# Q and K strips filled in interleaved rows from SBUF, in two halves of the planes, in a fused attention and mixture-of-experts kernel

## The chip, the cores and the metric

The kernel runs on one core of one Trainium2 chip. The metric is device time in microseconds (us) of one launch. Three runs of the kernel before gave 945.32, 946.5 and 951.3 us, so the median is 946.5 us. One more execution was profiled; its time stands in the table below.

## The reference

The input x holds 32 sequences of 256 tokens with 128 features. What is computed:

```python
xn = _layernorm(x)
x = x + attn(xn) + ffn(xn)

# attn: 16 heads of 8
q = (xn @ Wq + bq)
k = ((xn @ Wk + bk) @ Wl + bl)
v = ((xn @ Wv + bv) @ Wl + bl)
attn = softmax(einsum('bhqd,bhkd->bhqk', q, k) * scale)
out = einsum('bhqk,bhkd->bhqd', attn, v) @ Wo + bo

# ffn: 8 experts of 512, the two best of each token
logits = (xn @ gate_w + gate_b) / TEMP
gate_probs = softmax(where(top-2 of logits, logits, -inf))
h = gelu(einsum('bsd,edf->bsef', xn, w1) + b1)
out = einsum('bse,bsed->bsd', gate_probs, einsum('bsef,efd->bsed', h, w2) + b2)
out = layernorm(out) * ln_g + ln_b
```

## The kernel before, in words

**Blocks and halves.** The 8192 tokens are worked in 16 blocks of 512 (two sequences). The 16 heads of a block stand in four planes g (`PL`) of four heads j. A block has 16 units (two heads of one sequence), numbered so that units 0 to 7 lie in planes 0 and 1 and units 8 to 15 in planes 2 and 3. Each block has two halves:

- The *max half* has seven steps (`STEPS`). TensorE computes scores for the row maximum (L1380, `max_scores`), DVE reduces them (L1016), and between them the tiles of the expert layer run. A tile is 256 sorted tokens of one expert: ACT copies the turned tokens (L706), TensorE multiplies them with the first weights (L1452, "up"), ACT applies gelu (L721), TensorE multiplies with the second weights (L1465, "down"), DVE adds the bias (L1030). There are 85 tiles, dealt to the blocks by `SHARE`. Six of the units of the next block's maximum are done early, in the soft half before.
- The *soft half* computes the scores once more with the maximum as one more row of the product (L1406), ACT takes the exponential (L728, 16 units), TensorE multiplies with V (L1419). Beside it Q, K and V of block b + 2 are made: `split_q(b + 2)` at unit 6 and `split_k(b + 2)` at unit 9 on DVE (L987 and L996, first instructions at L991 and L1000).

**Strips.** float32 products are done with the high and the low part of Q and K. DVE leaves them in `q_hl` and `k_hl` (128 partitions, the two parts beside each other). The score product wants them as strips: `Qs` and `Ks`, 32 partitions for each j, of which 24 hold (high, high, low) of Q against (high, low, high) of K, and one more holds the maximum against −1. In the kernel before the strips go through device memory. SP stores the splits in three transfers of 256 KB for each of Q and K at the end of the soft half (`store_q`, `store_k`, L354). ACT loads them in steps 1 to 4 of the next max half, a Q and a K strip of 192 KB in each step (`load_qk`, L681). The maximum goes from `mT` to memory and back (`store_m` L374, `load_m` L379) in two sides of two planes each; the second side's load is the last that SP does in the max half.

**Weights of the tiles.** `load_w(q)` (L329) brings the 322 KB record of the tile's expert into one of four buffers (`WB`). SP issues it in `after_tile(q - 4)` (L342), as soon as that tile's output is ready (`y_done`), behind the store of that output (L345) and the load of a later tile's tokens `xg` (L338). 

**What sets the order.** Nothing schedules the kernel: each engine's program is written out by hand and runs in that order, and semaphores alone tie them together. SP's queue carries the stores, `xg` and `w_buf`; ACT's queue carries the strips, between ACT's own work; POOL's queue carries the indirect sends and gathers. At the start ACT waits for the first K (`load_first_k`, L686), then issues `clear_first`, which zeroes `xs_dram`, and only then may POOL send tokens there (L542).

## Time and profile before

| what | value |
|---|---|
| median of three runs | 946.5 us (945.32 to 951.3) |
| profiled execution, time | 942.74 us |
| profiled execution, span | 941.0 us |
| granted TensorE clock, mean | 0.91 of full speed |
| TensorE busy | 809.3 us (86%) |
| VectorE (DVE) busy | 624.5 us (66%) |
| ScalarE (ACT) busy | 493.5 us (52%) |

The span is the time from the first to the last record of the profiled execution; what lies around it is 1.7 us. Busy times are sums over instructions, so they tell how full an engine is on average and not which of them holds the others up at a given place. The granted clock says what share of 2.4 GHz TensorE was given; 0.5 is its lower level, 1.2 GHz.

### The profile page before, as it was taken

Reading aid. Unit: us, or ns where it says so; the run is one execution under the profiler, and the core shown is the slowest. Engines: PE = TensorE matmul, PEld = TensorE weight load, DVE = VectorE, ACT = ScalarE, POOL = GpSimd, SP = SyncE. Lnnn points to the kernel's source line nnn. Section 1 sums busy time; section 2 is a strip of 40 time slices with the busy share of each in tenths; the row PEclk is TensorE's granted clock in tenths of the full one; section 3 lists DMA queues with packets and bytes.
Section 4 is the critical chain, followed back from the end, with each engine's and each line's share of the span. In section 5 each row is a group of like instructions: output and inputs, shape, how many; then the busy total and the mean of one; then the engine's idle time right before and its main releaser. Section 6 shows DMA issues by size and latency. Waiting matters only on the chain.

```text
span 941.0 us, 19766 instructions
## 1 busy us (share of the span) xinstructions
PE 809.3 (86%) x7149; PEld 583.5 (62%) x7149; DVE 624.5 (66%) x1238; ACT 493.5 (52%) x800; POOL 363.3 (39%) x368
## 2 busy tenths in 40 slices
PE   5678889888999899989989998998999999976874
PEld 4654675755857567675757666585775857554433
DVE  7875646866567655566656665664668877786683
ACT  4315557355665555636565564646556565632463
POOL 3274110056476002754505010103627072426754
PEclk9558999979999899999999999999999999995577
DMA  5779964846646457585655648375674857552122
GB/s 169 234 219 290 284 197 160 259 139 173 177 150 181 135 141 202 148 225 171 176 154 160 191 126 205 108 181 148 189 217 126 243 178 178 165 125 74 45 51 89
DMA packets 109822, 159.49 MB, mean 169 GB/s; under 512 B 20016, under 2 KB 60592, under 8 KB 109728
## 3 DMA queue, kind: packets, MB, share of 16 engines
q1 hardware_dynamic: 83120, 106.42, 39.3%
q10 hardware_dynamic: 18416, 35.02, 13.6%
q0 software_dynamic: 8192, 16.79, 6.3%
q8 instruction: 59, 0.97, 0.4%
q14 instruction: 35, 0.29, 0.1%
HBM read 94.87 MB, written 65.36 MB: 170 GB/s over the span
## 4 chain that ended last, share of the span: by engine, by line
PE 51%; DVE 18%; issue 13%; DMA 6%; POOL 5%; ACT 3%; SPq 2%; ACTq 1%; POOLq 0%; DVEq 0%
PE ab_ps L1465 14%; PE c_ps L1452 13%; PE ab_ps L1419 7%; DVE mx L1016 6%; POOL xs_dram L542 5%; PE s_ps L1406 3%; PE s_ps L1380 2%; PE ab_ps L1262 2%; DVE o_sb L1038 2%; DMA xs_dram<-prob 2%; PE ab_ps L1429 1%; PE ab_ps L1264 1%; PE ab_ps L1263 1%; PE ab_ps L1369 1%; PE c_ps L1380 1%
## 5 line engine op out<-in xcount | busy, mean ns | idle before, releaser
L728 ACT ACTIVATE prob<-s_ps 128x1024 f32<-128x1024 f32 x251 | 248.6, 1024 | 145.0 <-PE s_ps L1406 144.9
L1016 DVE TENSOR_REDUCE mx<-s_ps 128x4 f32<-128x1024 f32 x160 | 187.6, 1215 | 41.0 <-PE s_ps L1380 40.9
L721 ACT ACTIVATE h<-c_ps,w_buf 128x256 f32<-128x256 f32 x340 | 136.5, 471 | 148.5 <-PE c_ps L1452 148.3
L1452 PE MATMUL c_ps<-xgT,w_buf 128*128 128x256 f32 x680 | 168.7, 392 | 28.0 <-issue 15.8
L1465 PE MATMUL ab_ps<-w_all,h 128*128 x1360 | 176.3, 285 | 10.5 <-DVE mT L1024 5.6
L1465 PEld LDWEIGHTS ab_ps<-w_all,h 128*128 128x128 f32 x1360 | 164.6, 198 | 18.3 <-issue 16.4
L1452 PEld LDWEIGHTS c_ps<-xgT,w_buf 128*128 128x128 f32 x680 | 125.1, 194 | 50.6 <-issue 21.9
L1419 PE MATMUL ab_ps<-prob,V 128*16 128x256 f32 x2048 | 148.0, 410 | 8.1 <-ACT prob L728 3.9
L542 POOL DMA_INDIRECT xs_dram<-xn,dest x128 | 123.9, 968 | 53.7 <-issue 37.6
L558 POOL DMA_INDIRECT yg<-y_dram,dest x128 | 122.8, 959 | 42.6 <-issue 37.2
L570 POOL TENSOR_TENSOR num<-num,rden 128x512 f32<-128x512 f32 x15 | 19.1, 1271 | 292.4 <-DMA rden<-r_dram 292.4
L1016 DVE TENSOR_REDUCE mx<-c_ps 128x4 f32<-128x1024 f32 x96 | 117.1, 1220 | 9.5 <-PE c_ps L1380 9.2
L1406 PE MATMUL s_ps<-Qs,Ks 25*128 25x256 f32 x1004 | 113.9, 343 | 8.0 <-ACT prob L728 5.8
L1406 PEld LDWEIGHTS s_ps<-Qs,Ks 25*128 25x128 f32 x1004 | 72.6, 199 | 69.2 <-issue 39.7
L1419 PEld LDWEIGHTS ab_ps<-prob,V 128*16 128x16 f32 x2048 | 48.8, 100 | 62.5 <-issue 17.6
L1038 DVE COPY o_sb<-ab_ps 128x512 f32<-128x512 f32 x60 | 41.1, 685 | 59.6 <-PE ab_ps L1419 54.4
L1380 PE MATMUL c_ps<-Ks,Qs 24*128 24x256 f32 x384 | 52.6, 355 | 20.1 <-DVE mx L1016 20.1
L1030 DVE TENSOR_TENSOR ysb<-ab_ps,w_buf 128x256 f32<-128x256 f32 x85 | 35.0, 412 | 52.4 <-PE ab_ps L1465 52.3
L1380 PE MATMUL s_ps<-Ks,Qs 24*128 24x256 f32 x640 | 49.4, 351 | 11.8 <-DVE mx L1016 11.8
L1380 PEld LDWEIGHTS s_ps<-Ks,Qs 24*128 24x128 f32 x640 | 30.1, 200 | 38.2 <-issue 22.4
L1380 PEld LDWEIGHTS c_ps<-Ks,Qs 24*128 24x128 f32 x384 | 31.7, 203 | 26.6 <-DVE mx L1016 26.5
L581 POOL TENSOR_TENSOR fin<-fin,lng_bc 128x512 f32<-128x512 f32 x16 | 20.6, 1287 | 67.3 <-DVE fin L1121 67.3
(172 smaller groups left out, 864.9 us busy)
## 6 DMA issues: line engine op xcount, KB each, us to landing
w_buf<-wrec SPq DMA_DIRECT2D x85, 322.0 KB, 4.7
q_dram<-q_hl SPq DMA_DIRECT2D x48, 256.0 KB
k_dram<-k_hl SPq DMA_DIRECT2D x48, 256.0 KB, 2.7
Ks<-k_dram ACTq DMA_DIRECT2D x64, 192.0 KB
Qs<-q_dram ACTq DMA_DIRECT2D x60, 192.0 KB
xg<-xs_dram SPq DMA_DIRECT2D x85, 128.0 KB, 4.2
y_dram<-ysb SPq DMA_DIRECT2D x85, 128.0 KB
xs_dram<-yg ACTq DMA_DIRECT2D x10, 512.0 KB, 6.9
```

The source lines that it names most:

```text
L542: nc.gpsimd.indirect_dma_start(xs_dram[SLOTS[g]], bass.IndirectOffsetOnAxis(ap=dest[:, t, k:k + 1], axis=0), xn[:, t, :], None).then_inc(s ...
L558: nc.gpsimd.indirect_dma_start(yg[:, c % YG, t, k, :], None, y_dram[g], bass.IndirectOffsetOnAxis(ap=dest[:, c * T + t, k:k + 1], axis=0)) ...
L721: nc.scalar.activation(h[:, q % 2, c, :], c_ps[:, c // 2, c % 2 * TS:(c % 2 + 1) * TS], ACT.Gelu, bias=w_buf[:, q % WB, B1 + c:B1 + c + 1] ...
L728: nc.scalar.activation(prob[:, n % PSLOTS], soft_banks(b, n), ACT.Exp, scale=SCALE).then_inc(exp_done, 1)
L1016: nc.vector.tensor_reduce(mx[:, 2 * s:2 * s + 2, 4 * g + j:4 * g + j + 2].rearrange("p u j -> p j u"), banks.rearrange("p j (u k) -> p j u ...
L1030: nc.vector.tensor_tensor(ysb[:, q % YB, :, :], b_ps[:, 0:TS].rearrange("p (u d) -> p u d", u=2), w_buf[:, q % WB, B2:REC].unsqueeze(1).br ...
L1038: nc.vector.tensor_copy(o_sb[:, g, :], a_ps).then_inc(o_out, 1)
L1380: last = nc.tensor.matmul(banks[:, d, u * SEQ:(u + 1) * SEQ], Qs[rows, b % 2, g, s * SEQ + u * P:s * SEQ + (u + 1) * P], Ks[rows, b % 2, g ...
L1406: last = nc.tensor.matmul(soft_banks(b, n)[:, d, u * SEQ:(u + 1) * SEQ], Ks[rows, b % 2, g, s * SEQ + u * P:s * SEQ + (u + 1) * P], Qs[row ...
L1419: last = nc.tensor.matmul(a_ps[rows, s * SEQ:(s + 1) * SEQ], V1[:, b % 2, 2 * s + u, 4 * j + g, :], prob[:, (2 * m + j // 2) % PSLOTS, j % ...
L1452: last = nc.tensor.matmul(c_ps[:, c // 2, c % 2 * TS:(c % 2 + 1) * TS], w_buf[:, q % WB, c * P:(c + 1) * P], xgT[:, q % 2, :], start=True, ...
L1465: last = nc.tensor.matmul(b_ps[:, u * P:(u + 1) * P], h[:, q % 2, c, u * P:(u + 1) * P], w2_all[:, bass.ds(expert, 1), c, :].rearrange("p ...
```

## The change

The strips are laid out in another order of rows and are filled from SBUF. Row 4r + c of a strip holds element r of part c (c = 0, 1, 2); the rows with c = 3 are zero but for row 31, which holds the maximum against −1. Both strips are zeroed there once, by two transfers of 512 KB. The columns of the Q and K weights are permuted on DVE so that partitions 0 to 63 of `q_hl` and `k_hl` hold planes 0 and 1, and partitions 64 to 127 planes 2 and 3 (the "upper half"). One transfer then moves one part c of one half of the planes: from 64 partitions to every fourth partition of the strips, 128 KB. There are three for each half of Q and of K.

The lower halves go in steps 1 to 3 of the max half before the block: Q on ACT's queue, K on SP's. The upper halves of blocks 2 to 14 (`UPPER_LATE`) go on SP's queue at the start of the soft half, behind the last tile's `after_tile`. For blocks 0, 1 and 15 both halves go together. The stores to `q_dram`, `k_dram` and `m_dram` are gone; the maximum goes from `mT` to row 31 in one transfer of 16 KB. `split_q` and `split_k` of block b + 2 now wait until the transfers of block b + 1 have read `q_hl` and `k_hl`, where before they waited for the stores. The score products take 31 rows (maximum) and 32 rows (soft) where they took 24 and 25. TensorE waits for the lower halves ahead of a block's first unit, and for the upper halves ahead of its first unit of planes 2 and 3. The biases bq and blp, permuted too, come in four pieces each.

```diff
+UPPER_LATE = range(2, NB - 1)
...
-        W_FIRST, W_SMALL = 16 * 9, 16 * 7
+        W_FIRST, W_SMALL = 16 * 15, 16 * 7
-        STRIPS = 16 * 8
+        STRIPS = 16 * 3
...
-            def store_hl(strips, t, src, stored):
-                for c in range(3):
-                    sp.dma_start(strips[:, 8 * c:8 * c + 8, :, :].rearrange("j r g n -> (r g) j n"),
-                                 t[:, src[c], :].bitcast(F32)).then_inc(stored, 16)
...
+        def strips_of(t, side, c, i):
+            return t[c:P:4, side, i * PL // 2:(i + 1) * PL // 2, :].bitcast(F32)
+
+        def rows_of(t, c, i):
+            return t[i * P // 2:(i + 1) * P // 2, c, :].bitcast(F32)
...
+            def load_k(b, c, i):
+                if c == 0:
+                    sp.wait_ge(k_split, 2 * b + 2)
+                    if b >= 2:
+                        sp.wait_ge(soft_scored, UNITS * (b - 1))
+                sp.dma_start(strips_of(Ks, b % 2, c, i), rows_of(k_hl, (0, 1, 0)[c], i)).then_inc(k_in[i], 16)
+
+            def load_upper_q(b, c):
+                if c == 0:
+                    sp.wait_ge(q_split, 2 * b + 2)
+                    sp.wait_ge(soft_scored, UNITS * (b - 1))
+                sp.dma_start(strips_of(Qs, b % 2, c, 1), rows_of(q_hl, (0, 0, 1)[c], 1)).then_inc(q_in[1], 16)
...
                 for i in range(1, STEPS):
...
-                            store_m(b, side)
+                            load_m(b, side)
...
-                    if i == MT_STEPS[0] + 1:
-                        load_m(b, 0)
+                    if STRIPS_AT <= i < STRIPS_AT + 3:
+                        load_k(b + 1, i - STRIPS_AT, 0)
+                        if b + 1 not in UPPER_LATE:
+                            load_k(b + 1, i - STRIPS_AT, 1)
...
             def soft_half(b):
                 qs = tiles_of(b)
                 if len(qs) and b != LAST - 1:
                     after_tile(qs[-1])
+                if b + 1 in UPPER_LATE:
+                    for c in range(3):
+                        load_upper_q(b + 1, c)
+                    for c in range(3):
+                        load_k(b + 1, c, 1)
...
-                if b + 2 < NB:
-                    store_q(b + 2)
-                    store_k(b + 2)
...
+            sp.wait_ge(zeroed[0], 1)
+            for t in (Qs, Ks):
+                sp.dma_start(t[3:P:4, :, :, :].rearrange("x a g n -> x (a g n)").bitcast(F32), zero_src[0]).then_inc(zero_in, 16)
...
-            def load_qk(b, j):
-                if j == 0:
-                    act.wait_ge(q_stored, 48 * b + 48)
-                    act.wait_ge(k_stored, 48 * b + 48)
...
+            def load_q(b, c, i):
+                if c == 0:
+                    act.wait_ge(q_split, 2 * b + 2)
...
-            load_first_k()
+            for i in range(2):
+                for c in range(3):
+                    load_q(0, c, i)
             clear_first()
...
             def split_q(b):
                 dve.wait_ge(q_ps_ready, b + 1)
                 if b > 0:
-                    dve.wait_ge(q_stored, 48 * b)
+                    for i in range(2):
+                        dve.wait_ge(q_in[i], STRIPS * b)
...
                 if n == max_order(b)[0]:
-                    pe.wait_ge(qk_loaded, STRIPS * (b + 1))
+                    pe.wait_ge(zero_in, 32)
+                    pe.wait_ge(q_in[0], STRIPS * (b + 1))
+                    pe.wait_ge(k_in[0], STRIPS * (b + 1))
+                if n == next(m for m in max_order(b) if m >= UNITS // 2):
+                    pe.wait_ge(q_in[1], STRIPS * (b + 1))
+                    pe.wait_ge(k_in[1], STRIPS * (b + 1))
...
-                        rows = slice(32 * (j + d), 32 * (j + d) + 24)
+                        rows = slice(32 * (j + d), 32 * (j + d) + 31)
```

How the change moves instructions is shown at two places of block 9 that stand alike in blocks 2 to 13. The first is ACT's queue around steps 1 and 2 of the max half; "x4" counts alike rows, and the bracket names the semaphores waited for. Before:

```order
L706 COPY xgT<-ab_ps 128x256 [waits up_done,xg_ps_ready]
L681 DMA Qs<-q_dram 24x4x512 [waits soft_scored,k_stored,q_stored]
L681 DMA Ks<-k_dram 24x4x512
L721 ACTIVATE h<-c_ps,w_buf 128x256 [waits up_done,down_done,w_loaded1]
L721 ACTIVATE h<-c_ps,w_buf 128x256
L721 ACTIVATE h<-c_ps,w_buf 128x256 [waits up_done]
L721 ACTIVATE h<-c_ps,w_buf 128x256
L706 COPY xgT<-ab_ps 128x256 [waits up_done,xg_ps_ready]
L681 DMA Qs<-q_dram 24x4x512
L681 DMA Ks<-k_dram 24x4x512
```

After:

```order
L709 COPY xgT<-ab_ps 128x256 [waits up_done,xg_ps_ready]
L689 DMA Qs<-q_hl 32x2x512 [waits soft_scored,q_split]
L724 ACTIVATE h<-c_ps,w_buf 128x256 [waits up_done,down_done,w_loaded1]
L724 ACTIVATE h<-c_ps,w_buf 128x256
L724 ACTIVATE h<-c_ps,w_buf 128x256 [waits up_done]
L724 ACTIVATE h<-c_ps,w_buf 128x256
L709 COPY xgT<-ab_ps 128x256 [waits up_done,xg_ps_ready]
L689 DMA Qs<-q_hl 32x2x512
```

ACT issues one transfer in each of three steps where it issued two in each of four; the K transfers stand on SP's queue now. The second place is SP's queue around the start of the soft half. Before:

```order
L374 DMA m_dram<-mT 8x512 [waits mT_ready]
L379 DMA Qs<-m_dram 4x2x512 [waits m_stored1]
L345 DMA y_dram1<-ysb 128x256 [waits y_done]
L338 DMA xg<-xs_dram1 128x256 [waits xgT_ready,sent1]
L328 TENSOR_LOAD te [waits y_done,te_ready]
L329 DMA w_buf<-wrec 128x644
L354 DMA q_dram<-q_hl 32x4x512 [waits qk_loaded,q_split]
L354 DMA q_dram<-q_hl 32x4x512 x2
L354 DMA k_dram<-k_hl 32x4x512 [waits k_split]
L354 DMA k_dram<-k_hl 32x4x512 x2
L403 DMA xres<-in_x 128x2x256 [waits base_ready]
```

After:

```order
L384 DMA Qs<-mT 4x2x512 [waits mT_ready]
L361 DMA y_dram1<-ysb 128x256 [waits y_done]
L354 DMA xg<-xs_dram1 128x256 [waits xgT_ready,sent1]
L344 TENSOR_LOAD te [waits y_done,te_ready]
L345 DMA w_buf<-wrec 128x644
L379 DMA Qs<-q_hl 32x2x512 [waits soft_scored,q_split]
L379 DMA Qs<-q_hl 32x2x512 x2
L373 DMA Ks<-k_hl 32x2x512 [waits soft_scored,k_split]
L373 DMA Ks<-k_hl 32x2x512 x2
L407 DMA xres<-in_x 128x2x256 [waits base_ready]
```

The stores waited for the splits of block b + 2, made in this soft half; the upper halves in their place belong to block b + 1, whose splits are a half old, so they go out as soon as SP has issued the weights. The load of the second side of the maximum no longer stands behind a store.

## Rows read from the trace of the kernel before

**Rows 1.** The page: span, DMA busy tenths in 40 slices, the chain's engines.

```profile
span 941.0 us, 19766 instructions
...
DMA  5779964846646457585655648375674857552122
...
PE 51%; DVE 18%; issue 13%; DMA 6%; POOL 5%; ACT 3%; SPq 2%; ACTq 1%; POOLq 0%; DVEq 0%
```

**Rows 2.** TensorE's waits: waiter <- releaser: us in total, times, longest.

```profile
PE c_ps L1380 <- DVE mx L1016: 20.1, 30, 1.2
PE c_ps L1452 <- issue: 15.8, 14, 3.1
```

**Rows 3.** Timeline, blocks 9 and 12: start, us, engine, line, work [wait <- releaser].

```profile
569.25 0.35 SPq L329 DMA_DIRECT2D w_buf<-wrec  x1
...
572.47 0.37 ACT L706 COPY xgT<-ab_ps 128x256 f32<-128x256 f32 x1
...
577.34 3.18 PE L1452 MATMUL c_ps<-xgT,w_buf 128*128 128x256 f32 x7 [3.12 <-issue]
...
741.57 0.35 SPq L329 DMA_DIRECT2D w_buf<-wrec  x1
...
746.83 1.89 PE L1452 MATMUL c_ps<-xgT,w_buf 128*128 128x256 f32 x8
```

**Rows 4.** Windows: us, busy PE, PEld, DVE, ACT, POOL, clock, DMA share, GB/s.

```profile
514.00:529.00 15.00, 13.51 (x104) 11.00 (x102) 11.11 (x25) 6.83 (x15) 2.65 (x3) 1.00 0.97 263
529.00:553.00 24.00, 21.72 (x252) 13.47 (x250) 16.58 (x23) 15.45 (x17) 3.11 (x3) 1.00 0.44 142
734.00:750.00 16.00, 16.00 (x125) 13.76 (x123) 14.99 (x45) 7.90 (x20) 0.00 (x0) 1.00 0.99 264
```

**Rows 5.** The page's DMA queue of ACT: packets, MB, share of 16 engines.

```profile
q10 hardware_dynamic: 18416, 35.02, 13.6%
```

**Rows 6.** Timeline of block 4's end of the max half.

```profile
301.66 0.63 SPq L379 DMA_DIRECT2D Qs<-m_dram  x1
...
309.19 0.81 PE L1406 MATMUL s_ps<-Qs,Ks 25*128 25x256 f32 x8 [1.42 <-DMA Qs<-m_dram]
...
309.95 3.78 PE L1465 MATMUL ab_ps<-w_all,h 128*128 x16
```

**Rows 7.** Timeline of the start and of block 1's first tiles.

```profile
24.90 3.88 ACTq L686 DMA_DIRECT2D Ks<-k_dram  x4
...
44.30 1.21 POOL L542 DMA_INDIRECT xs_dram<-xn,dest  x1 [16.14 <-DMA xs_dram<-prob]
...
91.27 0.77 PE L1439 MATMUL ab_ps<-ident,xg 128*128 128x128 f32 x4 [1.07 <-DMA xg<-xs_dram]
...
92.77 3.68 PE L1452 MATMUL c_ps<-xgT,w_buf 128*128 128x256 f32 x8 [0.73 <-ACT xgT L712]
...
101.70 2.05 PE L1465 MATMUL ab_ps<-w_all,h 128*128 x16 [1.68 <-ACT xgT L706]
```

**Rows 8.** One line's instructions: ns min/median/max, and DMA to landing us.

```profile
L1380 PE MATMUL s_ps<-Ks,Qs x640: 271/379/579, 37.1 to 856.6; 24*128 24x256 f32 x160
...
L1452 PE MATMUL c_ps<-xgT,w_buf x680: 379/379/793, 92.8 to 834.6; 128*128 128x256 f32 x170
...
L1376 PEldq EVENT_SEMAPHORE  x16: 51/51/51, 36.3 to 851.8; - x16
```

**Rows 9.** Line 354 (stores of q_hl, k_hl): issue to landing.

```profile
DMA to landing us min/median/max: 2.4/2.7/6.2
```

**Rows 10.** Timeline of block 8's soft half: SP's queue and the split.

```profile
533.15 0.36 SPq L374 DMA_DIRECT2D m_dram<-mT  x1
...
536.79 0.56 SPq L379 DMA_DIRECT2D Qs<-m_dram  x1
...
539.34 0.35 SPq L329 DMA_DIRECT2D w_buf<-wrec  x1
...
541.79 0.75 DVE L991 TENSOR_SCALAR q_hl<-ab_ps,cols 128x512 fp32r<-128x512 f32 x1 [1.25 <-PE ab_ps L1264]
```

More of the change, by code:

```diff
@@ L415, in max_half @@
                     for side in range(2):
-                        store_m(0, side)
                         load_m(0, side)
@@ L672, in clear_piece @@
                               zero_src[1]).then_inc(cleared[1], 16)
-            def load_qk(b, j):
-                if j == 0:
-                    act.wait_ge(q_stored, 48 * b + 48)
-                    act.wait_ge(k_stored, 48 * b + 48)
+            def load_q(b, c, i):
+                if c == 0:
+                    act.wait_ge(q_split, 2 * b + 2)
                     if b >= 2:
                         act.wait_ge(soft_scored, UNITS * (b - 1))
-                for strips, src in ((Qs, q_dram), (Ks, k_dram)):
-                    act.dma_start(strips[32 * j:32 * j + 24, b % 2, :, :].bitcast(F32), src[j]).then_inc(qk_loaded, 16)
-            def load_first_k():
-                act.wait_ge(k_stored, 48)
-                for j in range(4):
-                    act.dma_start(Ks[32 * j:32 * j + 24, 0, :, :].bitcast(F32), k_dram[j]).then_inc(qk_loaded, 16)
+                act.dma_start(strips_of(Qs, b % 2, c, i), rows_of(q_hl, (0, 0, 1)[c], i)).then_inc(q_in[i], 16)
             def ln1_apply(b):
@@ L746, in max_half @@
                 if b == 0:
-                    for j in range(4):
-                        load_qk(1, j)
+                    for i in range(2):
+                        for c in range(3):
+                            load_q(1, c, i)
                     act.dma_start(wrec[:, :, 0:B1], w1).then_inc(wrec_stored, 16)
@@ L762, in max_half @@
                             take_xg(qs[i + 1])
-                    if 0 < b < LAST and STRIPS_AT <= i < STRIPS_AT + 4:
-                        load_qk(b + 1, i - STRIPS_AT)
+                    if 0 < b < LAST and STRIPS_AT <= i < STRIPS_AT + 3:
+                        load_q(b + 1, i - STRIPS_AT, 0)
+                        if b + 1 not in UPPER_LATE:
+                            load_q(b + 1, i - STRIPS_AT, 1)
             def soft_half(b):
@@ L791, in _ @@
             take_xTf(3)
-            load_first_k()
+            for i in range(2):
+                for c in range(3):
+                    load_q(0, c, i)
             clear_first()
@@ L827, in setup_b @@
                 nc.vector.tensor_copy(raw[:, 7, :], bv_col[:, :].broadcast_to((P, D))).then_inc(dve_const, 1)
-                nc.vector.tensor_copy(wq_hi[:, :], raw[:, 0, :]).then_inc(dve_const, 1)
+                for i in range(2):
+                    last = nc.vector.tensor_copy(by_strip(wq_hi[:, :], i), by_row(raw[:, 0, :], i))
+                last.then_inc(dve_const, 1)
                 dve.wait_ge(dve_const, 3)
-                nc.vector.tensor_tensor(wq_lo[:, :], raw[:, 0, :], wq_hi[:, :].bitcast(F32), ALU.subtract)
+                for i in range(2):
+                    nc.vector.tensor_tensor(by_strip(wq_lo[:, :], i), by_row(raw[:, 0, :], i), by_strip(wq_hi[:, :].bitcast(F32), i), ALU.subtract)
+                    nc.vector.tensor_copy(by_strip(raw[:, 10, :], i), by_row(raw[:, 4, :], i))
                 dve.wait_ge(setup_pe, 1)
@@ L989, in split_q @@
                 if b > 0:
-                    dve.wait_ge(q_stored, 48 * b)
+                    for i in range(2):
+                        dve.wait_ge(q_in[i], STRIPS * b)
                 nc.vector.tensor_scalar(q_hl[:, 0, :], b_ps, cols[:, 0:1], None, ALU.add).then_inc(q_split, 1)
@@ L998, in split_k @@
                 if b > 0:
-                    dve.wait_ge(k_stored, 48 * b)
+                    for i in range(2):
+                        dve.wait_ge(k_in[i], STRIPS * b)
                 nc.vector.tensor_scalar(k_hl[:, 0, :], b_ps, cols[:, 3:4], None, ALU.add).then_inc(k_split, 1)
@@ L1022, in take_mT @@
                 if b > 0:
-                    dve.wait_ge(m_stored[side], 16 * b)
+                    dve.wait_ge(m_loaded[side], 16 * b)
                 nc.vector.tensor_copy(mT[:, side, :], bank[0:H // 2, :]).then_inc(mT_ready, 1)
@@ L1053, in norm_o @@
                 if g == 0:
-                    dve.wait_ge(q_stored, 48 * NB)
+                    for i in range(2):
+                        dve.wait_ge(q_in[i], STRIPS * NB)
                 nc.vector.reciprocal(rec_t[:, g, :, :], ps[:, :, :, HD]).then_inc(o_step, 1)
@@ L1404, in soft_scores @@
                     for d in range(2):
-                        rows = slice(32 * (j + d), 32 * (j + d) + 25)
+                        rows = slice(32 * (j + d), 32 * (j + d) + 32)
                         last = nc.tensor.matmul(soft_banks(b, n)[:, d, u * SEQ:(u + 1) * SEQ],
```

61 lines of the change are left out of this document (23 added, 38 removed).

## The prediction

> **What bounds the kernel now.** I read the page first. Its chain of waits lies half on TensorE, while transfers hold only 6% of it, so the kernel is a TensorE kernel with DVE next [rows 1]. That would make a change of transfers worth little. But the DMA line of the 40 slices swings between 1 and 9 tenths [rows 1], and an average over such slices hides the full ones. So I went to the waits of TensorE. The reader is to see two groups there. One is DVE's maximum, 20.1 us in 30 pieces, none over 1.2 us: a partner that keeps pace. The other is the up product L1452, which waits 15.8 us in 14 pieces of up to 3.1 us for something that the profile calls "issue" [rows 2]. That word says only that no engine released it.
>
> The timeline of block 9 tells what did [rows 3]. The turned tokens were ready at 572.47 + 0.37 = 572.84, and nothing of TensorE stood before the product, yet it began at 577.34 after a wait of 3.12 us. What is left of its inputs is the tile's weights, issued at 569.25, that is 8.1 us before. In block 12 a tile has 746.83 − 741.57 = 5.3 us from issue to use, and waits for nothing. So the 322 KB of weights take between 5 and 8 us there. The waits of the group lie in the max halves of blocks 5 to 11, from step 3 on.
>
> Why so long is in the windows [rows 4]. In the max half of block 8 (514 to 529) the DMA engines are busy 0.97 of the time and move 263 GB/s; in the soft half behind it (529 to 553) 0.44 at 142 GB/s. The weights share a full system with strips, tokens and stores, and land in a queue of others' bytes. The strips of a max half are 8 transfers of 192 KB, 1.57 MB.
>
> **What the change removes there.** After it, six transfers of 128 KB run in the max half, 0.79 MB, and six in the soft half, where three stores of 256 KB for each of Q and K, 1.57 MB, stood before. So the max half loses 0.79 MB. What that is in time: ACT's queue, most of whose bytes are strips, moved 35.02 MB at 13.6% of 941 us, which is 128 us of all 16 engines, or 274 GB/s [rows 5]. 0.79 MB is then 2.9 us of a full DMA system in each max half. The strips were spread over four steps, so some 0.7 us of it a step is taken away, and this adds up over the steps, because in a full system each late transfer pushes the next. From step 3 on, two to three us of the backlog are gone: about as much as the longest wait, 3.1 us.
>
> I take three quarters of the 15.8 us, −12. It could be all of it, −16, and it could be nothing (the first rival below). Why not all: DVE was busy 14.99 of 16 us in the max half of block 12, where no weights were late and TensorE was busy all 16 [rows 4], so where the weights come in time DVE's maximum takes part of what was won. One of the late products was also followed by matmuls at the slower clock: the eight of L1452 take 1.89 us at full clock [rows 3], and seven of them here 3.18. I count −1 for all such places, between 0 and −2.
>
> **The start.** At 24.90 ACT, having waited for the first K to be stored, issues four strip loads of 3.88 us in all, and only behind them zeroes `xs_dram`; POOL's first send waits for that until 44.30, 16.14 us [rows 7]. After the change ACT waits for the split of Q alone and issues six transfers. The stores' landing, 2.4 us at the least [rows 9], drops out of this path. The sends form one long row of POOL's, so block 1's tiles begin earlier by as much. There TensorE waits 1.07 us for tokens (91.27), runs the first up product at the slower clock (3.68 us in place of 1.89), and waits 1.68 us (101.70) while ACT is late [rows 7]. ACT is late because it stands in its own queue with strip loads, of which it now issues three in place of eight. I count −1.07 − 1.68, and −0.9 for half of the slower clock's 1.8: −3.7. Bounds: 0, if the zeroing is late for another reason, and −4.5 with all of the clock. What is added there are two transfers of 512 KB of zeros, 3.8 us at the rate above, and six more small ones for the bias pieces. They lie beside the layer norms of the start; if the first maximum waits for half of it, +2, which is a bound.
>
> **Block 4.** The maximum's first side was issued at 301.66, and the soft scores waited for it until 309.19: 7.5 us for 16 KB, 1.42 us of it a stall, and the down product behind ran 3.78 us for sixteen where block 1's sixteen took 2.05 [rows 6, 7]. After the change no store stands before this load and the DMA system is less full. I count the wait and 1.0 of the 1.7 us: −2.4, bounds 0 and −3.2.
>
> **More rows in the products.** 24 rows become 31, and 25 become 32. The matmul of 24 rows has a median of 379 ns and that of 128 rows, with the same 256 columns, also 379 [rows 8]. So this costs 0; the bound from these rows is 0 on either side.
>
> **More waits.** An EVENT_SEMAPHORE of TensorE's queue takes 51 ns [rows 8]. Four more in each of 15 blocks are 3.1 us if none is hidden, 0 if all are; they stand in a queue that runs ahead of the products, and I take 1.
>
> **The new deadline.** `split_q(b + 2)` may not overwrite `q_hl` until the upper halves of block b + 1 have read it. Take block 8 [rows 10]. Before, SP stored the maximum at 533.15, stood until 536.79 for its landing, and only then went on to the tile store and to the weights at 539.34. That stand, 536.79 − 533.15 − 0.36 = 3.3 us, goes, so the weights go out at 536.1. Behind them come three Q transfers at up to 0.63 us each (that is what the maximum's load with its strided rows took, rows 6): the last issue ends at 538.4. Landing takes 2.7 us in the median of the stores of the same tiles [rows 9]: 541.1. The split began at 541.79. So it is in time, by 0.7 us. Behind a waiting split on DVE's queue stand the early maxima of the next block and the copies of the attention output, for which TensorE waits, so a late split is paid in full. For the blocks in which it is late now and then I take +1. The bounds are 0, and, with the longest landing of 6.2 us [rows 9] in every one of 13 blocks, 544.6 − 541.79 = 2.8 each, +36. K's three come behind Q's and have three units more. SP also issues one K transfer in each of steps 1 to 3 now. It stands behind that step's weights and ahead of the next tile's store, for whose output SP waits anyway, so I count 0. The bound is 0.63 us for each of the 14 late products, +8.8.
>
> **The sum.** −12 − 1 − 3.7 − 2.4 + 1 + 1 = −17.1 us. The profiled execution took 942.74 us, 3.8 under the median, so on its own scale that gives 925.6; on the median's, 946.5 − 17.1 = 929.4 us. I predict the latter, since the runs to come are medians.
>
> **The rivals.** *The weights are late anyway.* If a strip transfer from SBUF, out of 64 partitions into 32 spread ones, runs at half the rate, 0.79 MB takes the DMA system 5.7 us, as 1.57 MB do now; the max half stays full and the 13 us do not come. For it: nothing in this kernel moves SBUF to SBUF, so no row shows the rate. Against it: ACT's queue, mostly from 24 partitions' rows, reached 274 GB/s [rows 5], as much as the whole system in its full window [rows 4]. Left are −3.7 − 2.4 + 2 = −4.1: 942.4 us. Chance 0.16. The Trainium skill, page "SBUF — State Buffer", section "Door 1: The DMA port swizzle (why [64,N] ≈ [32,N])", says that a DMA's bandwidth goes by how many of the 16 SBUF ports its partitions reach, and that 64 contiguous partitions reach only 8, while every fourth partition reaches all; the sources here are 64 contiguous ones. By that rule the read side is halved and this rival, with its 942.4, is the outcome. The trace speaks against it, with the 274 GB/s of strips of 24 partitions in a row.
>
> *DVE takes half.* The weights come in time, but DVE is the next limit in most of the steps, as in block 12 [rows 4], and 7.9 of 15.8 us are won: −7.9 − 0.5 − 3.7 − 2.4 + 2 = −12.5, 934.0 us. For it speaks that DVE's waits are many and short [rows 2]; against it, that where the weights were late DVE was busy 11.11 of 15 us [rows 4], so it had room. Chance 0.11.
>
> *The split waits for its readers: slower.* The upper Q transfers land late in every soft half, since they are issued in one burst behind the weights, and `split_q` holds DVE. At 6.2 us of landing this is 36 us in 13 blocks, 929.4 + 35 = 964.4 us. It decides from 17.1/13 = 1.3 us a block, that is a landing of 4.7 us. For it: 6.2 does occur; against it: the soft half is 0.44 full [rows 4], and the stores' median of 2.7 was measured there. Chance 0.08, half of it under 956.
>
> **Chances and range.** The forecast has 0.65. A measurement of this kernel can tell about 1%, 937.0 and 956.0. Faster by over 1%: forecast and DVE, 0.76. Within 1%: late weights and half of the slow case, 0.20. Slower: 0.04. The range goes down to 916: all of the 16 us, 2 of clock, 4.5, 3.2, nothing added, give 946.5 − 25.7 = 920.8, and 5 more stand for a less full DMA system that also frees stalls on POOL and DVE, which I did not count. Up it holds the late weights at 942.4, so 943. The forecast's own range, its terms at their bounds but the rivals', is 921 to 936.
>
> **What would show it.** In the profile after: L1452's waits for "issue" under 5 us in total, the DMA share in the max halves of blocks 5 to 11 under 0.9, POOL's first send at about 42, no wait of the soft scores for the maximum in block 4, medians of 379 ns for the products with 31 and 32 rows, and no wait of `split_q` for a transfer. It is wrong if L1452 still waits over 10 us, if DVE waits for `q_in` in most soft halves, or if a strip transfer takes the DMA engines more than 1 us for 128 KB.

## The result and the profile after

The changed kernel took 913.87 us in the median of four runs (909.1 to 919.11), the kernel before 946.16 us in the same comparison. The ratio is 0.965, with a 95% interval of 0.958 to 0.972. Two repetitions, on two chips, gave 914.41 against 942.47 (ratio 0.972, 0.968 to 0.976) and 917.15 against 942.23 (0.977, 0.971 to 0.982). The ratios leave out executions that lie over 1.5% above the fastest one of their kernel, the medians do not. So the change wins 25 to 32 us by the medians, and 2.3 to 3.5% by the ratios. The prediction was 929.4 us, with a range from 916.0: the direction was right, and the gain came out at one and a half to two times the 17.1 us forecast.

The page of the changed kernel, to be read against [rows 1] and [rows 5]: span, clock, DMA slices, two queues, chain.

```profile
span 916.5 us, 19773 instructions
...
PEclk9999999979969899999999999999999999995576
DMA  5788653844534526475463717264662746351122
...
q1 hardware_dynamic: 79440, 98.69, 38.0%
q10 hardware_dynamic: 9584, 18.11, 6.4%
...
PE 54%; DVE 21%; issue 14%; POOL 6%; ACT 2%; DMA 2%; ACTq 1%; SPq 0%; POOLq 0%; DVEq 0%
```

The reader is to see that transfers fell from 6% of the chain to 2% (2 to 4% in three profiles of the changed kernel), and ACT's queue from 35.02 MB to 18.11, since K's strips now go on SP's (q1); the two queues together fell from 141.4 MB to 116.8. The 9s of the clock in the first slices are no faster clock; the first experiment says why. The profiled executions are 24.5 us apart in span (941.0 to 916.5).

TensorE's waits of the changed kernel, for [rows 2] (the maximum, the up product, and the soft scores):

```profile
PE c_ps L1401 <- DVE mx L1031: 20.0, 29, 1.2
...
PE c_ps L1473 <- ACT xgT L715: 10.1, 14, 0.7
...
PE s_ps L1427 <- ACT prob L731: 6.8, 4, 3.7
...
PE c_ps L1473 <- issue: 0.6, 1, 0.6
```

The up product's waits for "issue", 15.8 us in 14 pieces before, have shrunk to one of 0.6 us. DVE's maximum is unchanged at 20.0 us, so nothing of the gain was handed to it. The wait of the soft scores for the maximum is gone.

Where the 24.5 us lie is told by windows from the end of one soft half to the start of the next. The sums over the nine max halves of blocks 5 to 13, the kernel before first:

```profile
sum 299.31, PE 273.72 PEld 217.87 DVE 189.87 ACT 145.54 POOL 89.61; mean PE 30.41 PEld 24.21 DVE 21.10 ACT 16.17 POOL 9.96
```

and the changed kernel:

```profile
sum 278.96, PE 268.77 PEld 215.92 DVE 188.29 ACT 145.45 POOL 86.79; mean PE 29.86 PEld 23.99 DVE 20.92 ACT 16.16 POOL 9.64
```

20.3 us are won there. TensorE's idle time falls from 25.6 to 10.2 us, and its busy time by 5.0 us for the same instructions. The sums over the nine soft halves of the same blocks are 191.08 us in both kernels, to the hundredth. In block 1 the max half went from 44.35 to 39.98 us (−4.4), and in block 4 from 29.97 to 28.38 (−1.6). The soft halves of blocks 0 to 4 together are 3.8 us longer, since block 3's ran 27.08 us in place of 22.67, at a clock of 0.69 in place of 0.92.

The two kinds of half in the changed kernel are, for [rows 4], a six-tile max half with its soft half before, and a seven-tile one (columns as there):

```profile
517.40:538.50 21.10, 19.53 (x228) 12.40 (x227) 14.71 (x18) 14.81 (x15) 2.28 (x2) 1.00 0.40 116
538.50:567.65 29.15, 27.84 (x225) 22.03 (x224) 20.09 (x42) 15.07 (x32) 3.77 (x3) 1.00 0.54 151
...
695.89:728.11 32.22, 31.38 (x251) 25.53 (x251) 27.49 (x65) 17.01 (x37) 8.23 (x7) 1.00 0.58 160
```

The DMA share is 0.54 and 0.58 in these two max halves, 0.51 to 0.67 in the nine, where it was 0.64 to 0.76 before. The full window of [rows 4] was only the last 15 us of its max half, whose share as a whole was 0.72. The same 15 us of the changed kernel, with the columns as there:

```profile
502.40:517.40 15.00, 13.99 (x109) 11.50 (x108) 11.60 (x26) 6.83 (x15) 3.19 (x3) 1.00 0.79 232
```

No trace shows a six-tile half that is shorter than 29.15 us, with TensorE busy 27.84 of them, nor a seven-tile one under 32.2. Eight of the nine max halves stand within 0.3 us of these.

### The profile page after: what moved, and what is told of

It reads as the page before. It is cut to its first block, busy times and chain, and to the rows that moved or that the text cites. A ratio compares the mean times of both kernels' runs of the same rounds, so it can differ in the third digit from the quotient of the medians.

```text
span 916.5 us, 19773 instructions
## 1 busy us (share of the span) xinstructions
PE 807.9 (88%) x7149; PEld 583.9 (64%) x7149; DVE 623.8 (68%) x1242; ACT 493.5 (54%) x800; POOL 363.5 (40%) x368
## 3 DMA queue, kind: packets, MB, share of 16 engines
q10 hardware_dynamic: 9584, 18.11, 6.4%
## 4 chain that ended last, share of the span: by engine, by line
PE 54%; DVE 21%; issue 14%; POOL 6%; ACT 2%; DMA 2%; ACTq 1%; SPq 0%; POOLq 0%; DVEq 0%
PE ab_ps L1486 14%; PE c_ps L1473 14%; DVE mx L1031 8%; PE ab_ps L1440 7%; POOL xs_dram L552 5%; PE s_ps L1427 3%; PE s_ps L1401 3%; PE ab_ps L1278 2%; DVE o_sb L1053 2%; PE ab_ps L1450 2%; PE ab_ps L1280 1%; PE ab_ps L1279 1%; PE ab_ps L1385 1%; PE c_ps L1401 1%; DVE ysb L1045 1%
## 5 line engine op out<-in xcount | busy, mean ns | idle before, releaser
L1473 PE MATMUL c_ps<-xgT,w_buf 128*128 128x256 f32 x680 | 163.5, 383 | 11.8 <-ACT xgT L715 10.1
L1473 PEld LDWEIGHTS c_ps<-xgT,w_buf 128*128 128x128 f32 x680 | 122.6, 190 | 31.1 <-ACT xgT L715 13.4
L1031 DVE TENSOR_REDUCE mx<-c_ps 128x4 f32<-128x1024 f32 x96 | 117.1, 1220 | 10.3 <-PE c_ps L1401 9.8
L1427 PE MATMUL s_ps<-Qs,Ks 32*128 32x256 f32 x1004 | 115.6, 349 | 7.5 <-ACT prob L731 6.8
L1427 PEld LDWEIGHTS s_ps<-Qs,Ks 32*128 32x128 f32 x1004 | 73.7, 204 | 69.4 <-issue 38.4
L1401 PE MATMUL c_ps<-Ks,Qs 31*128 31x256 f32 x384 | 53.3, 359 | 20.6 <-DVE mx L1031 20.0
L1401 PE MATMUL s_ps<-Ks,Qs 31*128 31x256 f32 x640 | 49.2, 350 | 10.5 <-DVE mx L1031 10.5
L1401 PEld LDWEIGHTS s_ps<-Ks,Qs 31*128 31x128 f32 x640 | 29.9, 199 | 36.5 <-issue 22.4
L1401 PEld LDWEIGHTS c_ps<-Ks,Qs 31*128 31x128 f32 x384 | 32.4, 208 | 27.2 <-DVE mx L1031 26.4
```

Source lines behind the costliest of these rows:

```text
L1031: nc.vector.tensor_reduce(mx[:, 2 * s:2 * s + 2, at:at + 3:2].rearrange("p u j -> p j u"), banks.rearrange("p j (u k) -> p j u k", u=2), a ...
L1401: last = nc.tensor.matmul(banks[:, d, u * SEQ:(u + 1) * SEQ], Qs[rows, b % 2, g, s * SEQ + u * P:s * SEQ + (u + 1) * P], Ks[rows, b % 2, g ...
L1427: last = nc.tensor.matmul(soft_banks(b, n)[:, d, u * SEQ:(u + 1) * SEQ], Ks[rows, b % 2, g, s * SEQ + u * P:s * SEQ + (u + 1) * P], Qs[row ...
L1473: last = nc.tensor.matmul(c_ps[:, c // 2, c % 2 * TS:(c % 2 + 1) * TS], w_buf[:, q % WB, c * P:(c + 1) * P], xgT[:, q % 2, :], start=True, ...
```

## The experiments

Each run is compared with the kernel before on the same chip. The kernel before had medians of 942.47, 942.19 and 942.23 us on the three chips that served.

**The changed kernel once more.**

> The changed kernel once more, five rounds against the kernel before on the same chip. The two profiled executions differ by 942.74 - 919.11 = 23.6 us, the medians of the first comparison by 32.3. Theory A (the gain is the removed stalls, some 24 us, and the rest is scatter of the clock from run to run): a difference of 24 to 30 us here, and a profile whose span is shorter where its mean clock is higher. Theory B (the change itself raises the granted clock): a difference of 32 us or more again, with the clock of every run above that of the kernel before.

Measured: 914.41 against 942.47 us, 28.1 less. The clocks of its runs were 0.911 to 0.95, those of the kernel before 0.902 to 0.947. They overlap, and the difference is under 32 us: theory B falls.

Theory A also guessed that a shorter span goes with a higher mean clock. The mean, 0.918 for the span of 908.6 us and 0.94 for that of 916.5, speaks against it, but it can't be read so. Here are a window in block 0's soft half, whose last three columns are clock, DMA share and GB/s, and soft products, first of the profile with 0.94, then of the one with 0.918:

```profile
67.00:71.00 4.00, 3.44 (x16) 3.13 (x16) 0.00 (x0) 2.42 (x3) 2.98 (x4) 1.00 1.02 226
67.56 0.79 PE L1427 MATMUL s_ps<-Qs,Ks 32*128 32x256 f32 x4 [1.17 <-ACT prob L731]
89.10 0.40 PE L1427 MATMUL s_ps<-Qs,Ks 32*128 32x256 f32 x4
```
```profile
67.00:71.00 4.00, 2.83 (x17) 2.41 (x14) 0.00 (x0) 2.94 (x3) 3.08 (x4) 0.50 1.10 317
68.36 0.80 PE L1427 MATMUL s_ps<-Qs,Ks 32*128 32x256 f32 x4 [1.17 <-ACT prob L731]
```

Four soft products at 67.56 take twice the 0.40 us that they take at 89.10, and as long as in the other profile, so TensorE ran at the lower level in both, though the first profile gives 1.00 there. The three profiles with a mean above 0.93 all give 1.00 for this window, all others 0.50. From 91 us on the clock is 0.93 in the longer span and 0.94 in the shorter. Of the 7.9 us between them 4.5 lie in block 3's soft half (27.08 us at a clock of 0.69 against 22.55 at 0.93) and 3.8 behind block 14's. In the traces the soft halves of blocks 1 to 4 take anything from 21.1 to 28.6 us, wherever the slower clock falls.

**Both halves in the max half.** The edit:

```diff
-UPPER_LATE = range(2, NB - 1)
+UPPER_LATE = ()
```

> The changed kernel with UPPER_LATE empty: both halves of the planes move in the max half, 1.57 MB of strips there as in the kernel before, none in the soft half. Theory A (the strips' bytes fill the DMA engines of the max half and so make the weights late): the waits of the up product for its weights come back, 8 to 16 us of them, and the kernel takes 923 to 932 us. Rival C (not the bytes of the strips but their way through device memory, or the places in SP's and ACT's queues, made the weights late): the waits stay under 3 us and the time within 3 us of the changed kernel's. If the strips from 64 partitions run at half the rate, the DMA share times the length of a max half grows by 5.7 us for the 0.79 MB; at the full rate by 2.9.

Measured: 927.9 us (ratio 0.985, 0.980 to 0.990), 13.5 more than the changed kernel on the same chip. Its waits of the up product, the sum of its nine max halves, and its page's row of ACT's queue:

```profile
PE c_ps L1473 <- issue: 7.6, 9, 1.8
```
```profile
sum 289.48, PE 270.30 PEld 216.47 DVE 193.37 ACT 145.39 POOL 90.07; mean PE 30.03 PEld 24.05 DVE 21.49 ACT 16.15 POOL 10.01
```
```profile
q10 hardware_dynamic: 12704, 23.22, 8.5%
```

The waits come back, 7.6 us, just under the 8 expected, and the nine max halves are 10.5 us longer than the changed kernel's. The 0.79 MB per block did it, with theory A. But the waits are not the 15.8 us of the kernel before, though the max half has the same 1.57 MB of strips again. As a whole it moves less: 49.5 MB in the nine halves where the kernel before has 54.3 (GB/s times length, summed). How much of this is the strips' way and how much the stores that are gone is not separated.

This run also gives the price of a strip transfer from SBUF. ACT's queue has 5.11 MB more than in the changed kernel, all of it such strips, and takes 19.8 us more of the 16 engines (8.5% of 923.5 us, less 6.4% of 916.5): 258 GB/s. And the DMA share times the length, summed over the nine max halves, is 183 us against 162, 2.3 us more in each for 0.79 MB, where the half rate would have been 5.7.

**The same bytes, from elsewhere.** The edit, on ACT's queue in blocks 2 to 14, steps 1 to 3:

```diff
+                        if b >= 2:
+                            c = i - STRIPS_AT
...
+                            act.dma_start(extra[c], w2_all[:, c, :, :].rearrange("p c d -> p (c d)")).then_inc(extra_done, 16)
```

> The changed kernel with three transfers of 256 KB more in steps 1 to 3 of the max halves of blocks 2 to 14, on ACT's queue, from the second weights in SBUF to device memory, for which nothing waits: 0.79 MB, what the change took out of the max half. Theory A: any 0.79 MB does it, so the waits for weights return, 8 to 16 us, 923 to 932 us. Rival C: under 3 us of waits, within 4 us of the changed kernel.

Measured: 925.46 us (0.981, 0.977 to 0.986), with these waits and this sum of the nine max halves:

```profile
PE c_ps L1482 <- issue: 6.5, 8, 1.5
```
```profile
sum 284.61, PE 270.03 PEld 216.38 DVE 189.59 ACT 145.51 POOL 88.08; mean PE 30.00 PEld 24.04 DVE 21.07 ACT 16.17 POOL 9.79
```

Nothing waits for these transfers. They slow the kernel by 8 to 11 us against the changed kernel's medians, 5.6 us of it in the nine max halves, and bring back 6.5 us of waits, less than the 8 expected. So it is the bytes in the max half, whoever owns them.

**The same bytes in the soft half.** The same three transfers, ahead of the exponentials 2, 4 and 6:

```diff
+                    if 2 <= b < LAST and n in (2, 4, 6):
...
+                        act.dma_start(extra[c], w2_all[:, c, :, :].rearrange("p c d -> p (c d)")).then_inc(extra_done, 16)
```

> The changed kernel with the same three transfers of 256 KB more in each of blocks 2 to 14 as in the run with more bytes, but issued in the soft half. Theory A (only bytes in the full max half cost anything, since the soft half has DMA time to spare): 913 to 917 us, waits for weights under 1.5 us. Rival D (every byte costs, wherever it stands, or the upper halves land late and hold the split): 920 us or more, or waits of DVE's split for a transfer.

Measured: 918.93 us (0.981, 0.975 to 0.988), between the two expectations. The trace is theory A's in the main: no wait for weights, nine max halves of 278.66 us, and soft halves of 191.47, 0.4 more than without. But one split did wait for its reader in block 8:

```profile
528.99 0.75 DVE L1013 TENSOR_SCALAR q_hl<-ab_ps,cols 128x512 fp32r<-128x512 f32 x1 [1.65 <-DMA Qs<-q_hl]
```

That is the deadline of the prediction's slow rival. It exists, and it takes 0.79 MB more in the soft half to be missed once, for 1.65 us of DVE's time and 0.4 us of the half. The few us of the median above the changed kernel's have no place in the trace.

**The kernel before with the late upper halves alone.** Strips still go through device memory, in 24 rows; the loads of planes 2 and 3 of blocks 2 to 14 stand on SP's queue at the start of the soft half:

```diff
+            def load_upper(b):
...
+                for strips, src in ((Qs, q_dram), (Ks, k_dram)):
+                    for j in range(4):
+                        sp.dma_start(strips[32 * j:32 * j + 24, b % 2, PL // 2:PL, :].bitcast(F32),
+                                     src[j, :, PL // 2:PL, :]).then_inc(qk_upper, 16)
```

> The kernel before, strips through device memory as ever, with one idea of the change alone: the loads of planes 2 and 3 of blocks 2 to 14 (eight of 96 KB) move from the max half to SP's queue at the start of the soft half. Theory A (0.79 MB less in the max half is worth half of the late weights wherever the strips come from): waits for weights fall from 15.8 to 5 to 9 us and the time to 930 to 936 us. Rival E (the maximum's round trip on SP's queue and the stores' tail at the start of the max half matter as much): waits stay over 10 us, 938 us or more.

Measured: 924.66 us in the median of four runs from 918.32 to 931.31 (0.989, 0.980 to 0.998), under the 930 to 936 us of theory A. The sum of its nine max halves, and the first of POOL's sends:

```profile
sum 278.92, PE 268.61 PEld 215.86 DVE 191.87 ACT 145.51 POOL 86.61; mean PE 29.85 PEld 23.98 DVE 21.32 ACT 16.17 POOL 9.62
```
```profile
43.85 1.21 POOL L556 DMA_INDIRECT xs_dram<-xn,dest  x1 [15.80 <-DMA xs_dram<-prob]
```

No wait for weights is left, and the nine max halves are 278.92 us long, as in the changed kernel. This one edit gives all that the change gives there, without a byte less to move: 0.79 MB per block were only moved to where the DMA engines had time. And block 1's max half is 39.92 us, also as in the changed kernel, although POOL's sends begin at 43.85, nearly as before. Block 0's soft half took 26.15 us here in place of 22.78, though, so block 1 began 3.3 us later (92.08 for 88.81) and its tokens had that much more time.

**The maximum straight from mT, alone.** The kernel before, with the store removed and the load reading `mT`:

```diff
-                sp.wait_ge(m_stored[side], 16 * b + 16)
+                sp.wait_ge(mT_ready, 2 * b + side + 1)
...
-                             m_dram[side].rearrange("(g j) n -> j g n", j=4)).then_inc(m_loaded[side], 16)
+                             mT[:, side, :].bitcast(F32)).then_inc(m_loaded[side], 16)
```

> The kernel before with one part of the change: the maximum goes from mT straight to its row of the strips (16 KB), without the store to device memory. Theory A: the wait of block 4 (1.4 us, with the slower clock behind it 2.4) goes and SP no longer stands 3.3 us before the weights at the start of a soft half, but the weights of the max half stay as late as they were: 942 to 945 us, 13 us or more of waits for weights left. Rival C: SP's stand for the maximum is what makes the weights late: 936 us or less, waits for weights under 8 us.

Measured: 938.45 us against 942.47, but with a ratio of 0.999 (0.994 to 1.004): no difference that can be told. Its rows:

```profile
PE c_ps L1452 <- issue: 10.7, 14, 1.6
...
PE s_ps L1406 <- DMA Qs<-mT: 1.4, 3, 0.8
```

The trace stands between the theories. The longest wait is halved, 1.6 for 3.1 us, and the sum is 10.7 for 15.8, so SP's stand for the maximum did delay some weights. Two profiles with the weights' way unchanged gave 15.8 and 17.0 us, so this is more than their scatter. The wait for the maximum in block 4 is gone; in its place the soft scores wait for it in three other blocks. Fourteen products are still late.

**The zeroing issued first, alone.** In the kernel before:

```diff
-            load_first_k()
             clear_first()
+            load_first_k()
```

> The kernel before with ACT's zeroing of the first token buffer issued ahead of its four K strip loads at the start, nothing else. It isolates the start: the sends of block 1's tokens can begin earlier. Theory A: the first send moves from 44.3 to about 40, block 1's waits for tokens and for the late copy shrink, and its max half (44.35 us before, 39.98 in the changed kernel) loses 2 to 4.4 us: 938 to 941 us, with the waits for weights at 14 to 17 us as before. Rival: the zeroing only pushes the strips back, the first maximum starts later by as much, 942 to 945 us, and block 1's gain in the changed kernel came from its lighter queue of ACT.

Measured: 938.91 us against 942.19 (ratio 1.002, 0.997 to 1.007), no difference. The first send came at 42.87 in place of 44.30, no more, and no longer waited for the zeroing. What followed on ACT's queue became late:

```profile
29.30 4.75 ACTq L686 DMA_DIRECT2D Ks<-k_dram  x4
...
35.80 1.11 PE L1288 MATMUL s_ps<-ident,xn 128*128 128x128 f32 x4 [10.27 <-ACT xn L692]
...
42.87 1.21 POOL L542 DMA_INDIRECT xs_dram<-xn,dest  x1 [14.71 <-DVE dest L966]
...
70.58 0.81 PE L1406 MATMUL s_ps<-Qs,Ks 25*128 25x256 f32 x8
```

ACT waits for K's stores to land before it issues these loads, and it issued them at 29.30 in place of 24.90 [rows 7]: so the stores, issued about when the 3 MB of zeros were, landed later. Its layer norms stand behind, so the normalized tokens keep TensorE waiting 10.27 us, where the wait was 5.6, and the first soft half began at 70.58 in place of 66.03. Block 1's max half lost 1.45 us of the 4.4. The rival had it for the kernel's time.

**The same in the changed kernel, and the opposite.** First ahead of the six Q transfers:

```diff
+            clear_first()
             for i in range(2):
                 for c in range(3):
                     load_q(0, c, i)
-            clear_first()
```

> The changed kernel with ACT's zeroing issued ahead of its six Q transfers of block 0. In the changed kernel it is issued at 28.3 and POOL's first send comes at 39.4. Theory A: it goes out some 4 us earlier, but the start of block 1 is no longer limited by the sends (no wait for tokens is left there), so 912 to 915 us, the same within the measurement. Rival: the sends still set block 1, and 3 us or more are won, 911 us or less.

Measured: 922.43 us (0.982, 0.974 to 0.990), slower than either expectation. The soft half of block 0 began at 70.59, against 65.07 to 66.39 in three traces of the changed kernel. Here it is ACT's own issuing that was held up, 10.46 us for the six transfers that took 4.43 in the changed kernel:

```profile
22.12 10.46 ACTq L689 DMA_DIRECT2D Qs<-q_hl  x6
```

Then behind two layer norms:

```diff
-            clear_first()
             ln1_apply(4)
             ln1_apply(5)
+            clear_first()
```

> The changed kernel with the zeroing of the first token buffer issued two layer norms later on ACT, behind ln1_apply(4) and (5), some 3 us later. Where it was issued 7 us earlier the soft half of block 0 began 5 us later (70.59 against 65.58), since its bytes held back the loads at the start. Theory A': later is better by the same rule, the soft half of block 0 begins 1 to 3 us earlier, block 1 still finds its tokens, and the kernel takes 911 to 914 us. Rival: the sends of POOL come 3 us later and block 1 waits for tokens, no gain or a loss of up to 3 us.

Measured: 916.08 us, beside 917.15 of the changed kernel on the same chip; the intervals of the ratios, 0.970 to 0.981 and 0.971 to 0.982, cannot tell them apart, and the 911 to 914 expected did not come. The soft half of block 0 began at 63.95, but this does not show the rule: ACT's six transfers, which stand ahead of the edit, had begun at 20.41, where three traces of the changed kernel have 21.03 to 23.75, and the zeroing followed their end by 0.3 us in place of 0.1. The edit hardly moved it.

**Is the way through SBUF worth more?** Both on one chip: the changed kernel, and the kernel before with the two edits shown above, the late upper halves and the direct maximum.

> The changed kernel again, beside the next two on one chip. The kernel before with the late upper halves alone gave a median of 924.7 us on its chip and a profiled span of 916.6, the changed kernel 914.4 on another chip with spans of 908.6 and 916.5. Theory F (the way through SBUF is worth nothing more in time, and the 10 us between the medians are scatter of chips and clocks): this one lies within 4 us of the next. Theory G (the way through SBUF and the direct maximum are worth some 5 to 10 us): it is 5 us or more ahead of the next.

> The kernel before with two parts of the change: the loads of planes 2 and 3 at the start of the soft half, and the maximum straight from mT; Q and K still go through device memory in 24 contiguous rows. Theory F: 913 to 918 us, within 4 us of the changed kernel, no waits for weights, max halves of blocks 5 to 13 at 279 us in sum. Theory G: 920 us or more.

Measured: 917.15 and 920.74 us, 3.6 apart. That is within the 4 of theory F for their distance, while 920.74 itself lies where theory G had it. The ratios are 0.977 (0.971 to 0.982) and 0.981 (0.976 to 0.987) and overlap. The trace shows the nine max halves at

```profile
sum 278.58, PE 268.67 PEld 215.80 DVE 188.22 ACT 145.46 POOL 88.10; mean PE 29.85 PEld 23.98 DVE 20.91 ACT 16.16 POOL 9.79
```

as in the changed kernel. Whether the way through SBUF is worth up to some 4 us beside this or nothing stays open.

## Why the prediction was wrong in size

**What bounds the kernel.** The reading held: the up product's wait for "issue" [rows 2] was a wait for weights, and the weights were late because the DMA engines were full in the later part of the max half [rows 4]. Four runs show it from four sides: bytes put back (twice, of different owners) bring the waits back, bytes put into the soft half do not, and moving the strips alone takes them away. The waits go with the time that the DMA engines are busy in a max half (DMA share times length, mean of the nine):

| kernel | DMA time of a max half | waits for weights | mean max half |
|---|---|---|---|
| before | 23.3 us | 15.8 us | 33.3 us |
| before, maximum straight from mT | 23.0 us | 10.7 us | 32.6 us |
| changed, more bytes | 20.5 us | 6.5 us | 31.6 us |
| changed, both halves in the max half | 20.3 us | 7.6 us | 32.2 us |
| before, late upper halves | 19.3 us | 0 | 31.0 us |
| changed | 18.0 us | 0.6 us | 31.0 us |

**The step that failed** is the first term of the sum, "three quarters of the 15.8 us, −12", together with "−1 for all such places". All of the 15.8 us came, but for 0.6. The relief was larger than the prediction's 2.9 us of DMA time in each max half: it was 5.3 us, 23.3 to 18.0, with 9.1 MB less in the nine halves where nine times 0.79 are 7.1. The run with both halves in the max half has 3.0 us less than the kernel before, and it kept half of the waits. And a wait cost more than its own length: the nine max halves got 20.3 us shorter for 15.2 us less of waits, 1.3 us for each. (Against the changed kernel the figure is 1.5 with both halves in the max half, 1.5 with the direct maximum alone, and 1.0 with more bytes.) 5.0 us of the 20.3 is recorded as busy time of the same instructions; 2.7 of it is the up product's (121.9 us for 496 of them before, 119.2 after, from the groups by line over blocks 5 to 14), more than half of that at the one place with the slower clock in block 9 [rows 3]. Where the other 2.3 lies was not settled. The measured value in the place of 13 is 20.3, with 1.6 more in block 4.

The reason for the three quarters was wrong too. It was that DVE would take part of the gain, since it was busy 14.99 of 16 us in a window of block 12 [rows 4]. In the changed kernel DVE's busy sum in the nine max halves is 188.3 us of 279 and its waits are as before. A window of 16 us with a busy partner is not a half of 32 us: over block 12's whole max half DVE is busy 27.49 of 32.22 us, and TensorE 31.38.

**The rivals.** *Weights late anyway*, by half-rate transfers, is refuted. Strips and zeros are now 26.2 MB of the 116.8 MB of the two hardware queues, which took 44.4% of 916.5 us, 407 us. At half of 274 GB/s the strips alone would need 191 us, and the other 90.6 MB would have had to run at 420 GB/s, against 263 in the full window [rows 4]. The run with both halves in the max half says it directly, with 258 GB/s and 2.3 us for 0.79 MB. (The kernel before has one transfer from SBUF to SBUF after all, 64 KB at its start, too small to read a rate from.) The Trainium skill, page "SBUF — State Buffer", section "Door 1: The DMA port swizzle (why [64,N] ≈ [32,N])", says that 64 contiguous partitions reach half of the ports. The 258 GB/s do not show a loss of half of the rate, for transfers that ran beside those of other queues; no run here has such a transfer by itself. *DVE takes half* did not happen. *The split waits for its readers* did not happen either: in the changed kernel's trace no split waits for a transfer. In the soft half shown the three Q transfers were issued 5.4 us after its start and the split came at 12.7:

```profile
522.34 0.35 SPq L345 DMA_DIRECT2D w_buf<-wrec  x1
522.80 1.85 SPq L379 DMA_DIRECT2D Qs<-q_hl  x3
524.75 2.32 SPq L373 DMA_DIRECT2D Ks<-k_hl  x3
...
530.07 0.75 DVE L1004 TENSOR_SCALAR q_hl<-ab_ps,cols 128x512 fp32r<-128x512 f32 x1 [1.24 <-PE ab_ps L1280]
```

It waited only for TensorE. The +1 for it was not needed, and neither was the +1 for four more waits on TensorE's queue: the soft halves are equal to the hundredth.

**The start**, −3.7. The size was near, block 1's max half lost 4.4 us, but it did not come by the path that I had named. By that path the stores' landing drops out ahead of the zeroing. In these two profiles the zeroing was issued hardly earlier, at 28.28 in place of 28.87; POOL's sends began at 39.40 in place of 44.30 since the 3 MB landed in 10.3 us in place of 14.6:

```profile
28.28 0.59 ACTq L676 DMA_DIRECT2D xs_dram<-prob  x1
...
39.40 1.21 POOL L552 DMA_INDIRECT xs_dram<-xn,dest  x1 [11.19 <-DMA xs_dram<-prob]
...
91.80 1.99 PE L1473 MATMUL c_ps<-xgT,w_buf 128*128 128x256 f32 x8 [0.73 <-ACT xgT L715]
```

Of the 4.4 us, 2.2 are busy time of TensorE: the clock of the half went from 0.96 to 1.00, and the first up product takes 1.99 us for 3.68 [rows 7], of which I had counted half. The other 2.2 are idle time, with both waits that I had named, 1.07 and 1.68. What ended them is not separated. They are gone in the kernel before with the zeroing first too, whose half still takes 42.90 us, at a clock of 0.96 and a DMA share of 0.88. The share is 0.87 before, 0.79 with the late upper halves alone (39.92 us) and 0.63 after, but the tokens had more time in the latter two as well. ACT's stand in its own queue, which I had named too, shrank: its longest idle time for "issue" in this half was 7.2 us before, 5.0 with the late upper halves alone, and none after. With the zeroing first in the changed kernel the half takes 41.27 us at a share of 0.60, all of its 1.3 us more in busy time at a clock of 0.96: so a part of the 4.4 us is the clock's and neither the tokens' nor the transfers'.

**Block 4**, −2.4. The wait for the maximum went, and its max half lost 1.6 us. The slower clock behind it stayed, and its soft half took 23.40 us for 23.41. The clock there does not come from that wait, which was 1.0 of the term. The wait in block 4 goes with the direct maximum alone, and it goes with the late upper halves alone, which keep the round trip: either was enough.

**More rows**, 0. As predicted: the medians of 31 and 32 rows are 379 ns like those of 24 [rows 8] and 25.

```profile
L1401 PE MATMUL s_ps<-Ks,Qs x640: 271/379/579, 36.7 to 832.6; 31*128 31x256 f32 x160
L1427 PE MATMUL s_ps<-Qs,Ks x1004: 271/379/579, 65.6 to 898.6; 32*128 32x256 f32 x168
```

**The scale and the range.** The forecast took off its terms from a median of 946.5; the larger samples gave 942.2 to 942.5. The lower end, 916, was set by every loss term at its bound and 5 us spare, while the bounds of the main term and its clock, 18 together, did not hold the 20.3 measured. That the median fell below 916 is not this term's doing alone: the 24.5 us between the profiled executions, taken from 946.5, are 922.0, inside the range. The other 8 us between the first comparison's medians stand in no trace.

## What to carry to other kernels

Look for a stall that the profile calls "issue" at a product whose operand comes by DMA, and take its distance from the transfer's issue; then read the DMA share half by half. If one half is full and the next is not, moving bytes between them can win without removing any: here one edit of where half of the strips are loaded gave the whole gain of the max halves. Price such a stall at its length at the least (each us of it cost 1.0 to 1.5 us here), and test a transfer mechanism by adding transfers that nobody waits for.

## What was not expected of the hardware

Zeroing one buffer of 3 MB 7 us earlier held up the engine that had issued it. In the kernel before, ACT stood until 29.30 in place of 24.90 for stores of K to land; in the changed kernel its next six transfers took 10.46 us to issue in place of 4.43. In the kernel before, TensorE's wait for normalized tokens grew from 5.6 to 10.3 us, and in both the first soft half came 4.5 to 5 us later.

The mean granted clock of a whole run, 0.90 to 0.95, is no measure of its time: the profiles above 0.93 show 1.00 in block 0's soft half, where the same products take as long as in the profiles that show 0.50. Single soft halves took 21.1 us at full clock and up to 28.6 where it was lower.
